# 104 gathers in place of 128 in an attentional factorization kernel, with TensorE working through pairs of units

## The chip, the cores and the metric

The kernel runs on one core of one Trainium2 chip. The metric is device time in microseconds (us) of one execution; lower is better. A kernel is run several times and the median is given. Every row shown further down comes from one profiled execution.

## The reference

512 samples, 26 categorical fields, an embedding table of 12,500 rows of 64 numbers for each field. For each sample, 26 rows are looked up, multiplied in all 325 pairs, scored, and pooled with softmax weights; 13 dense features are appended, the 77 features are normalised over the batch, and three dense layers follow.

```
embeds = emb_table[jnp.arange(F)[None, :], sx]            # (512, 26, 64)
bi = embeds[:, i1, :] * embeds[:, i2, :]                  # (512, 325, 64)
a = relu(einsum('bpd,da->bpa', bi, att_w_W) + att_w_b)    # 64 x 64 weights
scores = einsum('bpa,ao->bpo', a, att_d_W) + att_d_b      # (512, 325, 1)
att_out = sum(softmax(scores, axis=1) * bi, axis=1)       # (512, 64)
x = concatenate([att_out, dx], axis=-1)                   # (512, 77)
x = (x - mu) * rsqrt(var + EPS) * bn_gamma + bn_beta      # mean and variance over the 512 samples
x = relu(x @ w1 + b1); x = relu(x @ w2 + b2); x = relu(x @ w3 + b3)   # 256, 128, 64
out = sigmoid(x @ wf + bf)                                # (512,)
```

All is in 32-bit floats. Each pair weight multiplies the product of two embeddings, so the pooling is computed as the sum over i of e_i times the sum over j of w_ij e_j.

## The kernel before, in words

**Layout.** The 128 partitions are four quadrants of 32 (`C = 4`, `Q = 32`). A gather (L245, an indirect DMA that GpSimd issues) brings one embedding row of 64 numbers to each partition: quadrant c holds the 26 fields of one sample, and its rows 26 to 31 hold a second copy of fields 0 to 5. One gather so serves four samples, and 128 gathers serve 512. Four gathers make a *unit* of 16 samples (two half batches h, two kk, four c); there are 32 units u. The row numbers come from `sx`, loaded by SP's first DMA, wrapped and clipped by VectorE (L469 to L473), added to the field's base (L476, L478), turned by TensorE (L331) and cast to integers (L481, L482).

**One unit.** `turn(v)` (L258) transposes the unit's rows on TensorE, so that the 64 embedding numbers lie on partitions (h = 0 on 0 to 63, h = 1 on 64 to 127). ScalarE's `spread(v)` (L387, L388) copies the result to `emb_t` and extends it past 26 columns. VectorE's `products(v)` (L497, L499) forms the 325 pair products of 8 samples on each partition. `hidden(u, r)` (L273) multiplies them with the 64 x 64 weights in three rounds r of about 436 columns, into two halves of `z_ps` in turn; ScalarE's `relu(u, r)` (L395) empties a half. `scores(u, h)` (L287) multiplies with `att_d`, into one bank `s_ps` that collects a whole block of units.

**Blocks.** Units are grouped in blocks (8, 8, 8, 4, 4). When a block's scores are in, VectorE takes the maximum (L505, L507), ScalarE the exponentials (L403), VectorE scales them (L512 to L523), folds them to a 26 x 26 square (L526) and transposes 32 x 32 pieces (L533, `compact`). `diag_piece` (L189) copies the result to a block-diagonal tile `att_diag`, eight pieces for a block, half by ScalarE, half by VectorE. `pool_batch(q)` (L313) multiplies the embeddings of two units with it, and `pooling(q)` (L548, L552) finishes on VectorE. The first four blocks pool beside later units; the last block pools after everything else.

**Order.** Each engine's order is written out by hand. TensorE for unit u: turn of u + 1, `hidden` rounds 0 and 1, scores of u - 1, `hidden` round 2, one pooling batch where `POOL_AT` has one. ScalarE and VectorE follow the same list. Semaphores carry the waits; a wait on TensorE holds everything behind it. After the last unit come `keep_warm` matmuls (L327), which compute nothing that is used, the last block's softmax and pooling, the batch statistics (L562, L566), the normalisation and the dense layers (L364 to L378, L447, L623), the sigmoid (L458) and one output DMA by SP (L226).

The order of TensorE's unit is

```
for u in range(NU):
    for v in turns_at(u, 0): turn(v)
    hidden(u, 0)
    for v in turns_at(u, 1): turn(v)
    hidden(u, 1)
    if u > 0: scores(u - 1, 0); scores(u - 1, 1)
    hidden(u, 2)
    ...
    for q in POOL_AT.get(u, ()): pool_batch(q)
```

Of the kernel before, what the change touches and what calls it, by code (L numbers as in the profile page):

```python
# [14 lines left out]
H, C, K, T = 2, 4, 16, 4  # L15
# [9 lines left out]
NU = T * K // 2  # L25
# [5 lines left out]
PROD_RING, HID_RING = 3, 2  # L31

BLOCKS = ((0, 8), (8, 16), (16, 24), (24, 28), (28, 32))
LAST = len(BLOCKS) - 1
NQ = NU // 2
BATCH = 2 * 2 * C
FIRST_ROWS = 32
assert T * K * H * C == B and C * Q == 128 and H * D == 128 and NFULL + F // 2 == NPAIR


def afm_kernel(nc, dx, sx, table, att_w, att_wb, att_d, att_db, gamma, beta,
               w1, b1, w2, b2, w3, b3, wf, bf, out):
    with ExitStack() as ctx:
# [25 lines left out]
        dx_rows = sb("dx_rows", [128, T, FEA])  # L69

        sx_raw = sb("sx_raw", [128, C, F], I32)
        field_base = sb("field_base", [128, F], I32)
        sx_wrap = sb("sx_wrap", [128, C, F])
        sx_pos = sb("sx_pos", [128, C, F])
        sx_clip = sb("sx_clip", [128, C, F])
        rows_f = sb("rows_f", [128, C, Q])
        rows_all = sb("rows_all", [128, 128], I32)


        emb = sb("emb", [128, T * K, H, D])  # L80
# [7 lines left out]
        att_compact = sb("att_compact", [128, F, Q])  # L88
        att_diag = sb("att_diag", [128, 2, Q, C, F])
        pooled_i = sb("pooled_i", [128, 2, BATCH, F])  # L90
# [3 lines left out]
        bn_raw = sb("bn_raw", [FEA, T * H, 6])  # L94
# [22 lines left out]
        gathered = [sem(f"gathered{u}") for u in range(NU)]  # L117
# [13 lines left out]
        spread_ready = sem("spread_ready")  # L131
# [21 lines left out]
        WARM_GATHER, WARM_SOFTMAX, WARM_NORM = 12, 16, 18  # L153
        N_ATT, N_DENSE = 16 * 7, 16 * 13

        DX_AT = 2

        TURN_AT = {1: (0, 1), 2: (1, 1), 30: (29, 1), 31: (30, 1)}
        for v in range(3, 30):
            TURN_AT[v] = (v - 1, 0)  # L160

        def turns_at(u, place):
            return [v for v in range(1, NU) if TURN_AT[v] == (u, place)]

        def block_of(u):
            return next(b for b, (lo, hi) in enumerate(BLOCKS) if lo <= u < hi)

        def block_ended(u):
            return next((b for b, (_, hi) in enumerate(BLOCKS) if hi == u), None)


        POOL_AT = {}
        for b in range(LAST):
            lo, hi = BLOCKS[b]
            for i, q in enumerate(range(lo // 2, hi // 2)):
                POOL_AT.setdefault(hi + 4 + i if b < LAST - 1 else NU, []).append(q)
        LAST_Q = BLOCKS[LAST][0] // 2
        OWN_Q = BLOCKS[LAST - 1][0] // 2

        G_BANK = {OWN_Q: tr_ps[0][:, :], OWN_Q + 1: tr_ps[1][:, :], LAST_Q: z_ps[:, 0, :], LAST_Q + 1: z_ps[:, 1, :]}  # L180
        WARM_BANK = z_ps[:, 3, :]
# [4 lines left out]
        def diag_piece(copy, b, c, half, ready):  # L186
            part = 2 * (BLOCKS[b][1] - BLOCKS[b][0])
            quad, m = slice(Q * c, Q * (c + 1)), slice(half * part, (half + 1) * part)
            copy(att_diag[quad, b % 2, m, c, :], att_compact[quad, :, m].rearrange("p i m -> p m i")).then_inc(ready, 1)  # L189
# [4 lines left out]
        def _(sp):  # L194
            sp.dma_start(sx_raw[:, :, :], sx.rearrange("(g c) f -> g c f", c=C)).then_inc(sx_loaded, 16)
# [25 lines left out]
            for hh in range(2):  # L221
                sp.dma_start(dx_rows[:, 2 * hh:2 * hh + 2, D:FEA],
                             dx.rearrange("(t p) n -> p t n", p=128)[:, 2 * hh:2 * hh + 2, :]).then_inc(dense_loaded, 16)
# [6 lines left out]
        def _(pool):  # L230
# [7 lines left out]
            for n in range(T * K):  # L238
                for h in range(H):
# [3 lines left out]
                    elif g == FIRST_ROWS:  # L243
                        pool.wait_ge(rows_ready, 2)
# [6 lines left out]
        def _(pe):  # L251
# [25 lines left out]
            def scores(u, h):  # L277
# [13 lines left out]
                if h == 1:  # L291
                    mm.then_inc(scored, 1)
# [361 lines left out]
```

## Time and profile before

| | |
|---|---|
| median of 3 runs | 206.72 us (206.35 to 207.88) |
| the profiled execution | 206.78 us |
| its span, first to last instruction | 204.9 us |
| TensorE busy | 171.7 us (84%) |
| VectorE busy | 148.1 us (72%) |
| ScalarE busy | 128.6 us (63%) |
| GpSimd busy | 122.9 us (60%) |
| mean granted TensorE clock | 0.967 |

The span and the profiled time differ by 1.9 us, which lie outside the first and last instruction. Busy times are sums over the span and say nothing of order; matmuls are pipelined, so that TensorE's busy time counts overlaps only once and is not its peak rate. In the traces PE is TensorE, PEld its weight loads, DVE VectorE, ACT ScalarE, POOL GpSimd, and SPq the queue in which SP issues DMAs. A 32-bit matmul stands as two records. Times of rows in a timeline are counted from the span's start.

### The profile page before, as it was taken

The numbers are of one execution on the slowest core, as the hardware profiler recorded it, in microseconds if no ns is written. First come the engines' busy times: TensorE is split into PE (matmuls) and PEld (weight loads), VectorE is DVE, ScalarE is ACT, GpSimd is POOL, SyncE is SP. The second block draws the span as 40 slices with busy tenths as digits, with TensorE's granted clock in tenths as the row PEclk, the third lists the DMA queues.
The fourth block names the chain that finished last, engine by engine and source line by source line (L and its number), as shares of the span: only waits on it lengthen the run. The fifth ranks groups of instructions, "written<-read, shape, count | busy, mean of one in ns | idle before, by whom it ended". The sixth has DMA issues, their size and how long they took to land.

```text
span 204.9 us, 4202 instructions
## 1 busy us (share of the span) xinstructions
PE 171.7 (84%) x1721; PEld 72.1 (35%) x1721; DVE 148.1 (72%) x191; ACT 128.6 (63%) x200; POOL 122.9 (60%) x136
## 2 busy tenths in 40 slices
PE   2719889888887889999878879998798989993995
PEld 2602223222322223444222234442222333373991
DVE  5883587555568876888997776889977879586551
ACT  2004666766665997666669956667599678704243
POOL 2777777777777777777777777777777720000000
PEclk9965899999999999999999999999999999999799
DMA  0321111111111111111111111011110100000000
GB/s 17 67 32 29 30 26 26 30 26 26 29 26 29 33 28 24 30 26 29 26 29 26 26 29 26 26 30 28 29 28 21 32 16 5 0 3 0 0 0 4
DMA packets 6704, 4.84 MB, mean 24 GB/s; under 512 B 4303, under 2 KB 4636, under 8 KB 6685
## 3 DMA queue, kind: packets, MB, share of 16 engines
q0 software_dynamic: 4096, 4.20, 9.3%
q1 hardware_dynamic: 2588, 0.36, 1.2%
q8 instruction: 14, 0.23, 0.5%
q14 instruction: 6, 0.04, 0.1%
HBM read 4.55 MB, written 0.00 MB: 22 GB/s over the span
## 4 chain that ended last, share of the span: by engine, by line
POOL 42%; PE 22%; issue 18%; ACT 9%; DVE 5%; DMA 3%; ACTq 0%; DVEq 0%
POOL emb L245 42%; PE z_ps L273 8%; ACT hid L395 4%; PE s_ps L287 4%; ACT att_diag L189 3%; PE g_ps L313 2%; PE z_ps L327 2%; DMA emb<-in_L_rec_emb_table,rows_all 2%; PE z_ps L313 1%; DVE prod L497 1%; PE z_ps L364 1%; DMA sx_raw<-in_r_sx 1%; PE tr_ps L258 1%; ACT expd L403 1%; ACT emb_t L387 1%
## 5 line engine op out<-in xcount | busy, mean ns | idle before, releaser
L245 POOL DMA_INDIRECT emb<-in_L_rec_emb_table,rows_all x128 | 122.1, 954 | 41.9 <-issue 38.7
L395 ACT ACTIVATE hid<-z_ps,att_bias 128x872 f32<-128x872 f32 (+1 forms) x96 | 92.7, 986 | 44.0 <-PE z_ps L273 43.7
L497 DVE TENSOR_TENSOR prod<-tr_ps,emb_t 128x2496 f32<-128x2496 f32 x32 | 88.2, 2755 | 30.2 <-ACT emb_t L388 29.9
L273 PE MATMUL z_ps<-prod,att_w 64*64 64x436 f32 (+1 forms) x768 | 88.9, 557 | 6.7 <-DVE prod L499 5.4
L287 PE MATMUL s_ps<-hid,att_d_slide 128*32 128x325 f32 x512 | 41.6, 443 | 4.7 <-ACT expd L403 4.0
L273 PEld LDWEIGHTS z_ps<-prod,att_w 64*64 64x64 f32 x768 | 22.4, 134 | 45.5 <-issue 29.0
L287 PEld LDWEIGHTS s_ps<-hid,att_d_slide 128*32 128x32 f32 x512 | 13.7, 109 | 35.2 <-issue 17.1
L258 PE MATMUL tr_ps<-ident,emb 128*128 128x128 f32 x64 | 14.3, 306 | 12.5 <-DMA emb<-in_L_rec_emb_table,rows_all 12.5
L387 ACT COPY emb_t<-tr_ps 128x256 f32<-128x256 f32 x32 | 11.8, 369 | 14.3 <-PE tr_ps L258 14.1
L258 PEld LDWEIGHTS tr_ps<-ident,emb 128*128 128x128 f32 x64 | 6.6, 143 | 30.3 <-DMA emb<-in_L_rec_emb_table,rows_all 22.6
L189 ACT COPY att_diag<-att_compact 32x416 f32<-32x416 f32 (+1 forms) x20 | 15.4, 779 | 2.3 <-DVE att_compact L533 2.1
L548 DVE TENSOR_TENSOR pooled_i<-g_ps,emb_t 128x416 f32<-128x416 f32 x12 | 7.1, 588 | 9.6 <-PE g_ps L313 9.5
L327 PE MATMUL z_ps<-ident 128*128 128x128 f32 x92 | 12.9, 307 | 0.0
L327 PEld LDWEIGHTS z_ps<-ident 128*128 128x128 f32 x92 | 12.6, 222 | 0.3 <-issue 0.2
L313 PEld LDWEIGHTS g_ps<-att_diag,emb 128*64 128x64 f32 x192 | 8.8, 136 | 8.1 <-issue 7.5
L313 PE MATMUL g_ps<-att_diag,emb 128*64 128x104 f32 x192 | 11.2, 259 | 0.0
L552 DVE TENSOR_REDUCE pooled<-pooled_i 128x16 f32<-128x416 f32 x16 | 9.4, 586 | 0.5
L189 DVE COPY att_diag<-att_compact 32x416 f32<-32x416 f32 (+1 forms) x20 | 8.3, 454 | 0.3
L499 DVE TENSOR_TENSOR prod<-tr_ps,emb_t 128x104 f32<-128x104 f32 x32 | 8.2, 255 | 0.0
L388 ACT COPY emb_t<-tr_ps 128x48 f32<-128x48 f32 x32 | 6.6, 207 | 0.0
L484 DVE MEMSET att_diag<- 128x6656 f32 x1 | 5.6, 5605 | 1.3 <-issue 1.3
L403 ACT ACTIVATE expd<-s_ps,neg_max 128x325 f32<-128x325 f32 x5 | 2.7, 534 | 5.3 <-DVE neg_max L507 5.3
(69 smaller groups left out, 56.4 us busy)
## 6 DMA issues: line engine op xcount, KB each, us to landing
emb<-in_L_rec_emb_table,rows_all POOLq DMA_INDIRECT x128, 2.4
w_sb<-in_L_rec_w SPq DMA_DIRECT2D x1, 128.0 KB
w_sb<-in_L_rec_w SPq DMA_DIRECT2D x1, 77.0 KB
sx_raw<-in_r_sx SPq DMA_DIRECT2D x1, 52.0 KB, 1.8
b_sb<-in_L_rec_b SPq DMA_DIRECT2D x3, 0.5 KB
att_w<-in_L_rec_att_w_W SPq DMA_DIRECT2D x2, 16.0 KB, 2.1
att_bias<-in_L_rec_att_w_b SPq DMA_DIRECT2D x2, 0.2 KB, 2.3
att_d_slide<-in_L_rec_att_d_W SPq DMA_DIRECT2D x2, 0.2 KB, 2.3
```

Of the source, the lines that this page charges most:

```text
L189: copy(att_diag[quad, b % 2, m, c, :], att_compact[quad, :, m].rearrange("p i m -> p m i")).then_inc(ready, 1)
L245: nc.gpsimd.indirect_dma_start(emb[:, n, h, :], None, table.rearrange("f v d -> (f v) d"), bass.IndirectOffsetOnAxis(ap=rows_all[:, g:g + ...
L258: last = nc.tensor.transpose(tr_ps[v % 2][:, kk * 128:(kk + 1) * 128], emb[:, 2 * v + kk, :, :].rearrange("p h d -> p (h d)"), ident[:, :])
L273: mm = nc.tensor.matmul(z_ps[kk * A:(kk + 1) * A, 2 * (n % 2) + h, 0:width], att_w2[rows, :], cols[rows, kk, lo:lo + width], start=True, s ...
L287: mm = nc.tensor.matmul(s_ps[Q * c:Q * (c + 1), 0:NPAIR], att_d_slide[:, 2 * (K - 1 - w):2 * (K - 1 - w) + Q], hid[:, u % HID_RING, h, c * ...
L313: mm = nc.tensor.matmul(g_bank(q)[D * h:D * (h + 1), j * C * F:(j + 1) * C * F], emb[:, n, h, :], att_diag[:, b % 2, m, :, :].rearrange("p ...
L327: nc.tensor.matmul(bank[:, 0:128], ident[:, :], ident[:, :], start=True, stop=True)
L387: nc.scalar.copy(dst[:, :, 0:Q], src).then_inc(emb_t_ready, 1)
L395: nc.scalar.activation(hid[:, u % HID_RING, :, lo:lo + width], z_ps[:, 2 * (n % 2):2 * (n % 2) + 2, 0:width], ACT.Relu, bias=att_bias[:, : ...
L497: nc.vector.tensor_tensor(slot[:, :, 0:NFULL].rearrange("p x (s i) -> p x s i", i=F), left, right, ALU.mult).then_inc(prod_ready, 1)
L499: nc.vector.tensor_tensor(slot[:, :, NFULL:NPAIR], t[:, 0:X * Q].rearrange("p (x j) -> p x j", j=Q)[:, :, 0:F // 2], e[:, :, F // 2:F], AL ...
L552: nc.vector.tensor_reduce(pooled[:, q * BATCH:(q + 1) * BATCH], pooled_i[:, q % 2, :, :], AX.X, ALU.add).then_inc(pooled_done, 1)
```

## The change

The spare rows 26 to 31 of every quadrant, which held copies, now carry embedding rows of other samples. 26 gathers have 26 x 6 = 156 spare rows in a quadrant, room for 6 more samples of 26 fields. So 104 gathers bring 416 samples in the main rows (26 *main* units) and 96 in the spare rows (6 *extra* units, at places 7, 13, 19, 25, 29 and 31 of the 32).

- **Row numbers**: `sx` comes by five DMAs (three on SP, two on ScalarE's queue) and the field bases of the spare rows by four more on SP, from a tile that GpSimd makes; one VectorE add needs them all.
- **Turned back to rows**: after each main turn ScalarE copies the 48 spare columns to `extra_t` (`spread_extra`). For an extra unit it gathers 208 columns of them (`stage`), TensorE transposes them back (`unturn`), ScalarE copies the result to `emb` (`rows_again`), and the unit goes on as any other.
- **Pairs**: each engine's order is written for a pair p of units, with three places T, P and E in which turns and pooling batches stand.
- **Blocks** are now 6, 6, 6, 6, 4, 4. The diagonal pieces of the first four are issued as DMAs by SP, four for a block, those of the fifth are four copies, and `att_compact` is transposed into another element order.
- **The last block** has no diagonal tile: `pool_last` multiplies each quadrant's 26 rows alone (64 matmuls with 26 columns), and one multiply and one reduce of 832 elements follow.
- `dx` comes by 12 DMAs in place of 2, the output leaves by 8 in place of 1, and the 16 warming matmuls before the last pooling become 12.

```diff
-BLOCKS = ((0, 8), (8, 16), (16, 24), (24, 28), (28, 32))
+EXTRA_AT = (7, 13, 19, 25, 29, 31)
+MAIN_AT = tuple(v for v in range(NU) if v not in EXTRA_AT)
+NEEDS = tuple(s * UM + ((x + 1) * 2 * F - 1) // (2 * SPARE) for s in range(NS) for x in range(UE))
+BLOCKS = ((0, 6), (6, 12), (12, 18), (18, 24), (24, 28), (28, 32))
...
+        TURN_AT = {1: (0, "T"), 2: (0, "P"), 3: (0, "E"), 4: (1, "P"), 5: (1, "E"), 6: (2, "P"), 7: (2, "E")}
+        for v in range(8, NU):
+            TURN_AT[v] = (v // 2 - 1, "P" if v in EXTRA_AT else "T")
+        TURN_AT[NU - 1] = (NPOS - 2, "E")
+        UNTURN_AT = {v: (v // 2 - 1, "T") for v in EXTRA_AT}
+        UNTURN_AT[EXTRA_AT[0]], UNTURN_AT[NU - 1] = (2, "P"), (NPOS - 2, "P")
+        POOL_AT = {(6, "P"): [0], (7, "P"): [1], (8, "P"): [2], (9, "P"): [3], (10, "P"): [4], (11, "P"): [5],
+                   (12, "P"): [6], (13, "T"): [7], (13, "P"): [8], (14, "P"): [9], (15, "T"): [10], (15, "P"): [11]}
...
+        def diag_piece(copy, b, c, ready):
+            quad, m = slice(Q * c, Q * c + F), 4 * (BLOCKS[b][1] - BLOCKS[b][0])
+            copy(att_diag[quad, b % 2, 0:m, c, :], att_compact[quad, 0:m, :]).then_inc(ready, 16)
...
         def _(sp):
-            sp.dma_start(sx_raw[:, :, :], sx.rearrange("(g c) f -> g c f", c=C)).then_inc(sx_loaded, 16)
+            sp.dma_start(sx_raw[:, :, 0:F], sx[N_EXTRA:B, :].rearrange("(g c) f -> g c f", c=C)).then_inc(sx_loaded, 16)
+            for i in range(2):
+                sp.dma_start(sx_raw[i * KM:(i + 1) * KM, :, F:Q], extra_sx(i)).then_inc(sx_loaded, 16)
+            sp.wait_ge(base_made, 1)
+            for i in range(NS * H):
+                sp.dma_start(field_base[i * KM:(i + 1) * KM, F:Q],
+                             field_flat[:, :, :].rearrange("a e f -> a (e f)").rearrange("a (k q) -> a k q", q=SPARE)
+                             ).then_inc(base_loaded, 16)
...
+            for b in range(LAST - 1):
+                sp.wait_ge(compact_ready, b + 1)
+                if b == 0:
+                    sp.wait_ge(zeros_made, 6)
+                elif b > 1:
+                    sp.wait_ge(g_ready, BLOCKS[b - 1][0] // 2)
+                for c in range(C):
+                    diag_piece(sp.dma_start, b, c, diag_ready)
             sp.wait_ge(prob_ready, H)
...
+            def unturn(v):
+                pe.wait_ge(staged, EXTRA_AT.index(v) + 1)
+                pe.wait_ge(prod_ready, (v - 1) * 2)
+                for kk in range(2):
+                    last = nc.tensor.transpose(tr_ps[v % 2][:, kk * 128:(kk + 1) * 128],
+                                               extra_stage[:, kk, :, :].rearrange("p c j -> p (c j)"), ident[:, :])
+                last.then_inc(unturned, 1)
...
+            def pool_last():
+                lo, hi = BLOCKS[LAST]
+                pe.wait_ge(compact_ready, LAST + 1)
+                for n in range(2 * lo, 2 * hi):
+                    for h in range(H):
+                        m = 4 * (n // 2 - lo) + 2 * h + n % 2
+                        for c in range(C):
+                            j = (n - 2 * lo) * F
+                            mm = nc.tensor.matmul(z_ps[D * h:D * (h + 1), c, j:j + F], emb[Q * c:Q * c + F, n, h, :],
+                                                  att_last[Q * c:Q * c + F, :, m], start=True, stop=True)
+                mm.then_inc(g_ready, 1)
...
+            for p in range(NPOS):
+                u = 2 * p
                 hidden(u, 0)
                 hidden(u, 1)
                 if u > 0:
-                    scores(u - 1, 0)
-                    scores(u - 1, 1)
+                    scores(u - 1)
+                at_place(p, "T")
                 hidden(u, 2)
+                hidden(u + 1, 0)
+                at_place(p, "P")
+                if p == DX_PAIR:
+                    turn_dx()
+                hidden(u + 1, 1)
+                hidden(u + 1, 2)
+                scores(u)
+                at_place(p, "E")
+            scores(NU - 1)
+            for q in range(OWN_Q, LAST_Q):
                 pool_batch(q)
             keep_warm(WARM_SOFTMAX, WARM_BANK)
-            for q in range(LAST_Q, NQ):
-                pool_batch(q)
+            pool_last()
             keep_warm(WARM_NORM, WARM_BANK)
...
+            for p in range(NPOS):
+                for q in POOL_AT.get((p - 1, "P"), ()):
+                    if q != 9:
+                        pooling(q)
+                if block_ended(p) is not None:
+                    maxima(block_ended(p))
+                if block_ended(p - 1) is not None:
+                    weights(block_ended(p - 1))
+                    compact(block_ended(p - 1))
+                for q in POOL_AT.get((p, "T"), ()):
                     pooling(q)
+                for v in [v for v in range(1, NU) if TURN_AT[v][0] == p]:
+                    if v == NU - 1:
+                        pooling(9)
+                    products(v)
+            for c in range(C // 2, C):
+                dve.wait_ge(compact_ready, LAST)
+                diag_piece(nc.vector.tensor_copy, LAST - 1, c, diag_ready)
+            pooling(11)
             maxima(LAST)
+            pooling(OWN_Q)
             weights(LAST)
             compact(LAST)
+            pooling(OWN_Q + 1)
+            statistics(0)
+            pooling_last()
+            statistics(1)
```

## Rows read from the trace of the kernel before

**Rows 1.** Page, busy time of each engine in us, share of the span.

```profile
PE 171.7 (84%) x1721; PEld 72.1 (35%) x1721; DVE 148.1 (72%) x191; ACT 128.6 (63%) x200; POOL 122.9 (60%) x136
```

**Rows 2.** Timeline, GpSimd's gathers, first and last: start us, us, instruction.

```profile
4.80 1.10 POOL L245 DMA_INDIRECT emb<-in_L_rec_emb_table,rows_all  x1 [3.18 <-DVE rows_all L482]
...
164.63 0.94 POOL L245 DMA_INDIRECT emb<-in_L_rec_emb_table,rows_all  x1 [0.30 <-issue]
```

**Rows 3.** Waits, 23 to 123 us: TensorE's for gathers; then 123 to 181 us.

```profile
PE tr_ps L258 <- DMA emb<-in_L_rec_emb_table,rows_all: 9.8, 13, 1.1
...
PE s_ps L287 <- ACT expd L403: 1.9, 2, 1.0
```

**Rows 4.** Timeline, TensorE: turn of unit 0; then from turn 26 to turn 27.

```profile
11.37 0.55 PE L258 MATMUL tr_ps<-ident,emb 128*128 128x128 f32 x2 [2.52 <-DMA emb<-in_L_rec_emb_table,rows_all]
...
136.87 0.94 PE L313 MATMUL g_ps<-att_diag,emb 128*64 128x104 f32 x16
137.73 0.44 PE L258 MATMUL tr_ps<-ident,emb 128*128 128x128 f32 x2
138.10 1.70 PE L273 MATMUL z_ps<-prod,att_w 64*64 64x436 f32 x16
139.72 1.30 PE L287 MATMUL s_ps<-hid,att_d_slide 128*32 128x325 f32 x16
140.95 0.96 PE L273 MATMUL z_ps<-prod,att_w 64*64 64x432 f32 x8
141.84 0.44 PE L258 MATMUL tr_ps<-ident,emb 128*128 128x128 f32 x2
```

**Rows 5.** Timeline, SP's DMA issues at the start, and its last one.

```profile
0.75 0.39 SPq L195 DMA_DIRECT2D sx_raw<-in_r_sx  x1
...
2.40 0.60 SPq L198 DMA_DIRECT2D att_w<-in_L_rec_att_w_W  x1
...
203.33 0.27 SPq L226 DMA_DIRECT2D out_prob<-prob  x1
```

**Rows 6.** Timeline, VectorE's first add of the row numbers.

```profile
3.34 0.27 DVE L476 TENSOR_TENSOR rows_f<-sx_clip,field_base 128x104 f32<-128x104 f32 x1
```

**Rows 7.** Page, DMA issues: KB each, us from issue to landing.

```profile
att_bias<-in_L_rec_att_w_b SPq DMA_DIRECT2D x2, 0.2 KB, 2.3
```

**Rows 8.** Page, DMA queues: packets, MB, share of 16 engines' span.

```profile
q0 software_dynamic: 4096, 4.20, 9.3%
q1 hardware_dynamic: 2588, 0.36, 1.2%
```

**Rows 9.** Timeline, ScalarE: two rounds back to back.

```profile
97.90 1.86 ACT L395 ACTIVATE hid<-z_ps,att_bias 128x872 f32<-128x872 f32 x2 [0.51 <-PE z_ps L273]
```

**Rows 10.** Page, costliest groups: count | busy us, mean ns of one | idle before.

```profile
L497 DVE TENSOR_TENSOR prod<-tr_ps,emb_t 128x2496 f32<-128x2496 f32 x32 | 88.2, 2755 | 30.2 <-ACT emb_t L388 29.9
...
L387 ACT COPY emb_t<-tr_ps 128x256 f32<-128x256 f32 x32 | 11.8, 369 | 14.3 <-PE tr_ps L258 14.1
```

**Rows 11.** Timeline, TensorE after the last scores.

```profile
180.88 1.65 PE L313 MATMUL tr_ps<-att_diag,emb 128*64 128x104 f32 x32
182.45 3.84 PE L327 MATMUL z_ps<-ident 128*128 128x128 f32 x32
189.67 2.96 PE L313 MATMUL z_ps<-att_diag,emb 128*64 128x104 f32 x32 [3.38 <-ACT att_diag L189]
```

**Rows 12.** Timeline, VectorE after the last scores.

```profile
184.10 0.48 DVE L505 TENSOR_REDUCE neg_max<-s_ps 128x1 f32<-128x325 f32 x1
...
186.55 1.04 DVE L533 STREAM_TRANSPOSE att_compact<-att_skew 128x832 f32<-128x832 f32 x1
...
192.69 0.59 DVE L548 TENSOR_TENSOR pooled_i<-z_ps,emb_t 128x416 f32<-128x416 f32 x1
```

**Rows 13.** Busy time by stretch: PE, PEld, DVE, ACT, POOL, granted clock, DMA share, GB/s.

```profile
180.00:186.00 6.00, 6.00 (x79) 5.20 (x72) 4.29 (x13) 0.62 (x2) 0.00 (x0) 1.00 0.01 3
...
190.00:193.00 3.00, 3.00 (x35) 2.83 (x32) 1.49 (x3) 0.92 (x1) 0.00 (x0) 0.60 0.00 0
```

More of the change, by code:

```diff
@@ L404, in exponentials, with at_place @@
                                      accum_out=denom[:, 0:1]).then_inc(exp_done, 1)
-            def diagonal(b, c, half):
-                if c == 0 and half == 0:
-                    act.wait_ge(compact_ready, b + 1)
-                    act.wait_ge(zeros_made, 5)
-                    if b > 1:
-                        act.wait_ge(g_ready, BLOCKS[b - 1][0] // 2)
-                diag_piece(nc.scalar.copy, b, c, half, diag_ready)
+            def at_place(p, place):
+                for v in at(TURN_AT, p, place):
+                    spread(v)
+                    if v not in EXTRA_AT:
+                        spread_extra(v)
+                for v in at(UNTURN_AT, p, place):
+                    rows_again(v)
+                for v in at(STAGE_AT, p, place):
+                    stage(v)
@@ L434, in _ @@
+                if block_ended(p) is not None:
+                    exponentials(block_ended(p))
                 relu(u, 2)
-            exponentials(LAST)
-            act.wait_ge(compact_ready, LAST + 1)
-            act.wait_ge(g_ready, OWN_Q)
-            for c in range(C // 2):
-                for half in range(2):
-                    diag_piece(nc.scalar.copy, LAST, c, half, spread_ready)
+                relu(u + 1, 0)
+                at_place(p, "P")
+                relu(u + 1, 1)
@@ L442, in _ @@
+                relu(u + 1, 2)
+                at_place(p, "E")
+            act.wait_ge(compact_ready, LAST)
+            for c in range(C // 2):
+                diag_piece(nc.scalar.copy, LAST - 1, c, diag_ready)
+            exponentials(LAST)
             act.wait_ge(bn_step, 1)
@@ L550, in pooling @@
                                         ALU.mult).then_inc(g_used, 1)
                 dve.wait_ge(g_used, q + 1)
[L552 removed]
+                first, step = column(2 * q), column(2 * q + 1) - column(2 * q)
+                base = pooled[:, first:first + 1]
+                dst = bass.AP(base.tensor, base.offset, [list(base.ap)[0], [step, 2], [1, X]])
+                nc.vector.tensor_reduce(dst, half.rearrange("p (u x) i -> p u x i", x=X), AX.X, ALU.add).then_inc(pooled_done, 1)
```

364 lines of the change are left out of this document (195 added, 169 removed).

## The prediction

> **What bounds the kernel now.** I read the busy shares first, then GpSimd's timeline, then the waits, then TensorE's timeline. TensorE is busiest with 84%, GpSimd with 60% [rows 1], yet GpSimd's queue paces the kernel: its 128 gathers start every (164.63 - 4.80) / 127 = 1.26 us without a hole [rows 2], so a unit of four takes 5.0 us, and TensorE waits for gathers 13 times between 23 and 123 us, 9.8 us in all [rows 3]. The reader should see how thin that bound is. A unit without a pooling batch costs TensorE 141.84 - 137.73 = 4.11 us, in which it never stops; a batch adds 137.73 - 136.87 = 0.86 us, which makes 4.97 us [rows 4], the pace of the gathers. Fewer gathers therefore uncover TensorE almost at once. The last scores end at 180.88 (the next batch starts there), and a tail of 204.9 - 180.9 = 24.0 us follows [rows 11].
>
> **The start, later by 2.8 us.** Before the row-number add SP issues one DMA (0.75); now seven, three for `sx` and four for the field bases, before the `att` loads. At up to 0.60 us an issue [rows 5] the seventh starts at 0.75 + 6 x 0.60 = 4.35 and lands 2.3 us later [rows 7], at 6.65. From the add's start to the first gather it was 4.80 - 3.34 = 1.46 us [rows 2, 6], some 0.15 less with one add for two: first gather at 7.9, a shift of 3.1. With 0.39 us an issue it would be 0.75 + 2.34 + 2.3 + 1.3 = 6.7, a shift of 1.9. I take 2.8, as most issues in that queue are of the longer kind. ScalarE's two `sx` DMAs end before the seventh. The `att` loads move back by 3.6 us, and so does all behind them in SP's queue; the last `att` load, 3.7 us further on, is there before unit 0's products. The 10 added `dx` DMAs (6 us) end near 20, before `turn_dx` at about 45. All that is free.
>
> **The loop.** Gathers bind up to turn 11 only. Its data are main unit 10's: turn 0 was at 11.37, ten units later is 11.4 + 40 x 1.26 = 61.7, plus 2.8 = 64.5. Reckoning the pairs from turn 0 with the durations of rows 4, TensorE arrives there at about 63, later than in the old order because unit 1's products now start behind two rounds of unit 0. From there on every third to fifth unit needs no gather, so the data run ahead and TensorE's own work counts. Left at 64.5: 21 turns x 0.37 = 7.8; 70 rounds of (1.62 + 0.89) / 3 = 0.84 make 58.6; 24 scores x 1.23 = 29.5; 12 batches x 0.86 = 10.3; 5 `unturn` at a turn's 0.37 = 1.9 (the first is earlier). Sum 108.1 us.
>
> Do the others keep up? ScalarE empties two rounds in 1.86 us, 0.9 from start to start [rows 9], so a pair's six take 5.4; each unit's copy of 0.37 [rows 10] and the short ones, with `spread_extra` and a third of `stage` and `rows_again`, some 1.9: 7.3 of TensorE's 2 x 4.11 + 0.86 = 9.1 us. It also loses 18 of its 20 diagonal copies. VectorE's pair is two products of 2.76 us and their short parts, 6.0 [rows 10], a pooling 1.2 and a third of a block's 3.5 us of softmax work [rows 12]: 8.4. In the new order the block's exponentials have a whole round and more before the next block's first scores, so those stalls (1.9 us in two, rows 3) go; next late is the z half bank behind the two spreads at T. I put 1.0 us on what remains. Last scores end at 64.5 + 108.1 + 1.0 = 173.6, against 180.9: **-7.3 us**.
>
> **The tail, term by term.** (a) Last scores to last pooling's start was 189.67 - 180.88 = 8.8 us, with two poolings ahead of the maximum, then the last block's diagonal copies, until 189.67 [rows 11, 12]. Now the maximum comes at once, one pooling of 1.2 us hides the exponentials, and weights and `compact` (3.5 us from maximum to its end before) finish at about +4.6; but TensorE has two batches from +0.3 (after the four diagonal copies) and 24 warm records at 3.84 / 32 = 0.12 us, to +5.1. That is -3.7. If the warm matmuls did not cover, it would be 0.5 less. (b) `pool_last` has 64 matmuls, 128 records, for 32. A batch in the loop takes 0.86 us for 16, 0.054 each [rows 4], the two at 180.88 1.65 for 32, at a granted clock of 1.00; the last two took 2.96, 0.092 each, at 0.60, after 3.4 us in which TensorE stood still [rows 11, 13]. Now it does not stand still, so 0.054 x 128 = 6.9 us: **+3.9**. No row has 26 columns. From below, if columns decide, 0.054 x 26 / 104 x 128 = 1.7 us; from above, 0.092 x 128 = 11.8. I take 6.9 since the weights are as wide (64) as in the nearest row and each record brings its own. (c) One multiply and one reduce of 832 elements against 0.59 us each for the last batch of 416 [rows 12]: double, +1.1. (d) Eight output DMAs for one: seven more issues on SP between 0.27 and 0.60 us [rows 5], middle 0.44: **+3.1**; ends 1.9 and 4.2.
>
> Two rules of the Trainium skill bear on (b). TensorEngine Tiling (Instruction Overhead) says a matmul carries some 60 cycles and one of 1 column lasts as long as one of 60, so tiling should not cut a dimension that is already small; that speaks against 26 columns in eight tiles, and alone would make an estimate of 128 x 60 / 2.4 GHz = 3.2 us, a total 3.7 us lower than mine. TensorE: Matmul & The Clock Gate (LDWEIGHTS) prices a load by its columns, 64 / 1.2 = 53 ns, which the row's 0.054 us agrees with.
>
> **Sum.** -7.3 - 3.7 + 3.9 + 1.1 + 3.1 = -2.9 us. The profiled execution took 206.78 us (span 204.9), the median is 206.72, so **203.9 us**. A difference of under 1%, 204.7 to 208.8, I call no change, since a measurement of this kernel can't tell it from none.
>
> **Costed at nothing.** The diagonals' DMAs hide behind pairs. Block 3 has the least time: `compact` about 3 us into pair 13, batch 9 at place P of pair 14: 10.3 - 3.0 + 5.3 = 12.6 us. Its four DMAs have 4 x 26 x 24 = 2,496 runs of 104 bytes. SP's packets took 1.2% x 16 x 204.9 / 2,588 = 15 ns, the gathers' 9.3% x 16 x 204.9 / 4,096 = 74 ns [rows 8]. On 16 engines that is 2.3 or 11.5 us, with issue 2.4 and landing 2.3 together 7.0 or 16.2. I take 15 ns, since they are SP's. The strided `compact` may take longer than 1.04 us [rows 12] within VectorE's slack of 0.7 us a pair; only the last, which keeps the old order, is uncovered. For the packets the Trainium skill (DMA: Bandwidth & Descriptors, Why small descriptors are slow) says the penalty of small ones is HBM's alone and copies within SBUF are free of it, which is on the side of the 15; no row here has such a copy.
>
> **Rivals.**
> - *Columns decide in `pool_last`* (b at 1.7): 198.7 us. For: eight tiles in different quadrants and halves can run beside each other, and the rounds' four do in rows 4. Against: 0.054 us is hardly more than the streaming of 104 columns on two tiles leaves for weights, and each small matmul has a load. The page's 60 cycles would put it at 200.2. Chance 0.10.
> - *TensorE does not run through.* From turn 25 to the end the old kernel's units had stalls for products, relu and exponentials; some of them may be latency that pairs don't cure. At 0.2 us a unit for 21 units it is +4.2 - 1.0: 207.1, no change: the gathers never were more than a cover over TensorE. Chance 0.18.
> - *The tail is cold.* If TensorE stops before `pool_last` (a late `compact`), it runs at the 0.60 clock row's rate: +4.9, 208.8. Chance 0.12.
> - *Block 3's diagonal is late; slower.* 26 partitions don't divide by 16; on 13 engines at 74 ns the packets take 14.2 us, with issue and landing 18.9, so batch 9 waits 6.3 us, TensorE with all rounds behind it, ScalarE and VectorE after it: 210.2. It decides from about 12.6 us on and turns the sign at 17.5. For: thousands of small runs where there were none, on engines that also carry the gathers, which could land later around turn 11. Against: the 15 ns. Chance 0.14.
> - That the gathers go from 128 to 104 can't fail, the instructions are counted; it just may not matter, which is the second rival.
>
> **Numbers.** Forecast 0.46, of which 0.08 ends above 204.7; columns 0.10; stalls 0.18 (0.02 of it slower); cold 0.12 (half slower); diagonal 0.14 (0.12 slower). Faster 0.38 + 0.10 = 0.48; slower 0.02 + 0.06 + 0.12 = 0.20; no change 0.32. Range: down to 199.5, which takes in the 60-cycle value's neighbourhood and a short start, leaving about 0.08; up to 209.5, the cold tail and half of the diagonal rival, leaving 0.10.
>
> **What would show it.** First gather near 7.6 and the last before 139; waits for gathers gone after turn 11; turn-to-turn of 4.1 and 5.0 us from there; the last scores near 173.6; `pool_last` 6.9 us at a full clock; VectorE's last pair of pooling instructions 2.3 us; eight issues after the sigmoid, about 3 us. It is wrong if TensorE waits in the loop for relu, products or the diagonals by more than 1 us in total, if a gather lands late after 65 us, or if the tail from the last scores is not near 28.4 us.

## The result, and the profile after

The changed kernel takes 200.92 us (median of 4 runs, 200.88 to 201.18), against 206.53 us of the kernel before beside it: a ratio of 0.9728, 95% interval 0.9669 to 0.9786. That is 5.6 us less, where the forecast was 2.8 us less: the sign is right and the size is twice the forecast, though the time lies in the range. The profiled execution has a span of 199.1 us, 5.8 less than before.

The chain that ended last in the kernel before, by engine, and then the busy times and the same chain of the changed kernel:

```profile
POOL 42%; PE 22%; issue 18%; ACT 9%; DVE 5%; DMA 3%; ACTq 0%; DVEq 0%
...
PE 166.5 (84%) x1821; PEld 72.6 (36%) x1821; DVE 144.2 (72%) x170; ACT 119.7 (60%) x222; POOL 99.6 (50%) x113
...
PE 56%; POOL 20%; issue 8%; DVE 4%; SPq 2%; DMA 2%; ACT 1%; DVEq 0%
```

TensorE, with 56% of the chain for 22%, has taken GpSimd's place, which fell from 42% to 20%. The seven DMAs ahead of the row numbers, and the first gather (timelines of SP and GpSimd, start and length in us):

```profile
0.74 1.07 SPq L232 DMA_DIRECT2D sx_raw<-in_r_sx  x1
1.88 0.99 SPq L234 DMA_DIRECT2D sx_raw<-in_r_sx  x2
2.91 3.19 SPq L237 DMA_DIRECT2D field_base<-field_flat  x4
...
8.70 1.10 POOL L318 DMA_INDIRECT emb<-in_L_rec_emb_table,rows_all  x1 [6.84 <-DVE rows_all L604]
```

The base DMAs (the last four of the seven) take 0.80 us of SP's queue each, and the first gather is at 8.70, 3.9 us later than before [rows 2]. TensorE's loop: turns 8 and 9, turns 10 and 11 (each two turns in one row, x4), and a stretch further on:

```profile
55.44 0.68 PE L334 MATMUL tr_ps<-ident,emb 128*128 128x128 f32 x4
...
64.50 0.99 PE L334 MATMUL tr_ps<-ident,emb 128*128 128x128 f32 x4
...
117.38 0.65 PE L334 MATMUL tr_ps<-ident,emb 128*128 128x128 f32 x4
117.96 1.69 PE L357 MATMUL z_ps<-prod,att_w 64*64 64x432 f32 x16
119.58 0.93 PE L394 MATMUL g_ps<-att_diag,emb 128*64 128x104 f32 x16
120.44 1.69 PE L357 MATMUL z_ps<-prod,att_w 64*64 64x436 f32 x16
122.06 1.30 PE L371 MATMUL s_ps<-hid,att_d_slide 128*32 128x325 f32 x16
```

The row at 64.50 is 0.3 us longer than its like: turn 11's wait for its gather, and no later turn waits for one. From 66 to 171 us TensorE is busy 104.6 of 105 us at a granted clock of 1.00 (busy time by stretch: PE, PEld, DVE, ACT, POOL, granted clock, DMA share, GB/s):

```profile
66.00:120.00 54.00, 53.63 (x596) 20.31 (x588) 46.10 (x47) 42.52 (x81) 40.75 (x44) 1.00 0.20 37
120.00:171.00 51.00, 50.98 (x596) 20.91 (x594) 44.12 (x52) 38.07 (x66) 14.15 (x15) 1.00 0.13 22
```

The tail, after the last scores, which answers to [rows 11, 12] and the last of [rows 5]; TensorE, VectorE, SP, and SP's waits (total us, times, longest):

```profile
170.92 0.93 PE L394 MATMUL tr_ps<-att_diag,emb 128*64 128x104 f32 x16
171.69 0.88 PE L394 MATMUL g_ps<-att_diag,emb 128*64 128x104 f32 x16
172.50 2.94 PE L421 MATMUL tr_ps<-ident 128*128 128x128 f32 x24
175.37 1.48 PE L409 MATMUL z_ps<-att_last,emb 26*64 26x26 f32 x128
176.78 4.29 PE L421 MATMUL tr_ps<-ident 128*128 128x128 f32 x36
...
176.94 0.68 DVE L704 BATCH_NORM_STATS2 bn_raw<-feat 77x6 f32<-77x224 f32 x2
177.54 1.00 DVE L685 TENSOR_TENSOR pooled_i<-z_ps,emb_t 128x832 f32<-128x832 f32 x1
178.58 1.02 DVE L690 TENSOR_REDUCE pooled<-pooled_i 128x32 f32<-128x832 f32 x1
...
188.83 1.33 SPq L291 DMA_DIRECT2D out_prob<-prob  x2
190.20 4.25 SPq L295 DMA_DIRECT2D out_prob<-prob  x6
...
SPq L67 <- DMA out_prob<-prob: 4.2, 1, 4.2
```

The 128 records of `pool_last` (64 matmuls, two records each) take 176.78 - 175.37 = 1.41 us. The last sigmoid ends at 188.80, and the output still needs 10.3 us. The two profiles part like this, (a) to (d) being the prediction's terms of the tail:

| stretch | before, us | after, us | difference | forecast |
|---|---|---|---|---|
| start to end of the last scores | 180.9 | 170.9 | -10.0 | -7.3 |
| to the last pooling's start (a) | 8.8 | 4.4 | -4.3 | -3.7 |
| the last pooling on TensorE (b) | 2.9 | 1.4 | -1.5 | +3.9 |
| to the end of the last reduce (c) | 1.3 | 2.8 | +1.5 | +1.1 |
| to the end of the last sigmoid | 9.4 | 9.2 | -0.2 | 0 |
| to the end of the span (d) | 1.6 | 10.3 | +8.7 | +3.1 |
| sum | 204.9 | 199.1 | -5.8 | -2.9 |

Two errors of 5.4 and 5.6 us, in (b) and (d), cancel each other by luck; what makes the total differ from the forecast is the loop, by 2.7 us. The experiments take up (b), (d), the loop and the start.

### The profile page after: what moved, and what is told of

Same layout as the page of the kernel before. It is cut to its first block, busy times and chain, and to the rows that moved or that the text cites. A ratio compares the mean times of both kernels' runs of the same rounds, so it can differ in the third digit from the quotient of the medians.

```text
span 199.1 us, 4433 instructions
## 1 busy us (share of the span) xinstructions
PE 166.5 (84%) x1821; PEld 72.6 (36%) x1821; DVE 144.2 (72%) x170; ACT 119.7 (60%) x222; POOL 99.6 (50%) x113
## 3 DMA queue, kind: packets, MB, share of 16 engines
q1 hardware_dynamic: 13647, 1.40, 5.5%
## 4 chain that ended last, share of the span: by engine, by line
PE 56%; POOL 20%; issue 8%; DVE 4%; SPq 2%; DMA 2%; ACT 1%; DVEq 0%
PE z_ps L357 28%; POOL emb L318 20%; PE s_ps L371 15%; PE g_ps L394 5%; PE tr_ps L334 4%; DMA emb<-in_L_rec_emb_table,rows_all 1%; SPq L237 1%; PE z_ps L468 1%; DMA field_base<-field_flat 1%; PE tr_ps L394 1%; PE tr_ps L342 1%; DVE pooled_i L670 1%; PE z_ps L482 1%; SPq L232 1%; DVE pooled L690 1%
## 5 line engine op out<-in xcount | busy, mean ns | idle before, releaser
L318 POOL DMA_INDIRECT emb<-in_L_rec_emb_table,rows_all x104 | 98.5, 947 | 38.2 <-issue 31.4
L520 ACT ACTIVATE hid<-z_ps,att_bias 128x872 f32<-128x872 f32 (+1 forms) x96 | 89.8, 987 | 35.9 <-PE z_ps L357 35.7
L623 DVE TENSOR_TENSOR prod<-tr_ps,emb_t 128x2496 f32<-128x2496 f32 x32 | 88.1, 2754 | 24.9 <-ACT extra_t L499 12.8
L357 PE MATMUL z_ps<-prod,att_w 64*64 64x436 f32 (+1 forms) x768 | 85.2, 557 | 9.4 <-DVE prod L625 8.0
L357 PEld LDWEIGHTS z_ps<-prod,att_w 64*64 64x64 f32 x768 | 24.4, 135 | 47.1 <-issue 29.5
L491 ACT COPY emb_t<-tr_ps 128x208 f32<-128x208 f32 x32 | 10.8, 339 | 19.4 <-PE tr_ps L334 19.4
L662 DVE STREAM_TRANSPOSE att_compact<-att_skew 128x832 f32<-128x832 f32 x5 | 9.0, 1796 | 0.2
L492 ACT COPY emb_t<-tr_ps 128x96 f32<-128x96 f32 x32 | 8.2, 258 | 0.0
L421 PE MATMUL tr_ps<-ident 128*128 128x128 f32 x60 | 7.2, 278 | 0.0
L631 DVE TENSOR_REDUCE neg_max<-s_ps 128x1 f32<-128x325 f32 x6 | 3.0, 496 | 5.7 <-PE s_ps L371 5.7
L421 PEld LDWEIGHTS tr_ps<-ident 128*128 128x128 f32 x60 | 6.8, 192 | 0.2
```

The costliest lines, as they stand in the source:

```text
L318: nc.gpsimd.indirect_dma_start(emb[:, 2 * v + kk, h, :], None, table.rearrange("f v d -> (f v) d"), bass.IndirectOffsetOnAxis(ap=rows_all[ ...
L357: mm = nc.tensor.matmul(z_ps[kk * A:(kk + 1) * A, 2 * (n % 2) + h, 0:width], att_w2[rows, :], cols[rows, kk, lo:lo + width], start=True, s ...
L421: nc.tensor.matmul(bank[:, 0:128], ident[:, :], ident[:, :], start=True, stop=True)
L491: nc.scalar.copy(dst[:, :, 0:F], src[:, :, 0:F]).then_inc(emb_t_ready, 1)
L492: nc.scalar.copy(dst[:, :, F:FW], src[:, :, 0:FW - F]).then_inc(emb_t_ready, 1)
L520: nc.scalar.activation(hid[:, u % HID_RING, :, lo:lo + width], z_ps[:, 2 * (n % 2):2 * (n % 2) + 2, 0:width], ACT.Relu, bias=att_bias[:, : ...
```

## The experiments

### `pool_last`: tiles or columns

`same_tile`, the loops of `pool_last` turned round:

```diff
-                for n in range(2 * lo, 2 * hi):
-                    for h in range(H):
-                        for c in range(C):
+                for h in range(H):
+                    for c in range(C):
+                        for n in range(2 * lo, 2 * hi):
```

> The changed kernel with the loops of pool_last turned round, so that 16 records in a row use the same tile of TensorE (quadrant c, half h) where the changed kernel goes from tile to tile; the same 128 records of 26 columns, which took 1.41 us there, 0.011 us each. Theory A (the tiles take their weights and columns at the same time, so that the 0.054 us a record that I priced is hidden eightfold): 0.04 to 0.054 us each, 5 to 7 us in all, the kernel 4 to 5 us slower. Rival B (few columns alone make a record cheap): still about 1.4 us.

207.93 us in one run (before: 206.75). TensorE's timeline:

```profile
175.87 7.57 PE L409 MATMUL z_ps<-att_last,emb 26*64 26x26 f32 x128
183.36 6.03 PE L421 MATMUL tr_ps<-ident 128*128 128x128 f32 x36
```

The same 128 records take 7.49 us instead of 1.41. The average of 0.059 us a record mixes two clocks, however. Busy times by stretch, with the granted clock as third number from the end:

```profile
176.00:180.00 4.00, 4.00 (x89) 4.00 (x88) 1.91 (x6) 0.00 (x0) 0.00 (x0) 1.00 0.00 0
181.00:187.00 6.00, 6.00 (x44) 5.95 (x44) 2.94 (x7) 0.30 (x2) 0.00 (x0) 0.50 0.00 0
```

The clock fell at 180.2 us, while these records ran; in the changed kernel it is 1.00 in both stretches. By the trace's start times, 94 records start in the 4.4 us before it fell, 0.047 us each: 0.058 from one to the next inside a tile, and about 0.03 around each change of tile. The other 34 take 3.1 us at the lower clock, with 0.107 inside a tile. At full clock all 128 would so take about 6.0 us (an estimate, 128 x 0.047). That is within theory A's 5 to 7 us, more than four times the changed kernel's 1.41, and rival B is refuted. The other 1.5 us are the clock's, and so is the length of the warming matmuls behind them, 6.03 instead of 4.29 us; this is largely why the total lost 7.0 us where theory A said 4 to 5.

`wide`, 104 columns in each matmul:

```diff
-    z_ps[D * h:D * (h + 1), c, j:j + F], emb[...], att_last[Q * c:Q * c + F, :, m], ...
+    z_ps[D * h:D * (h + 1), c, 0:4 * F], emb[...], att_last[Q * c:Q * c + F, :, 4 * (m // 4):4 * (m // 4) + 4], ...
```

> The changed kernel with 104 columns instead of 26 in each of pool_last's matmuls (four times the work, into places that the pooling then misreads, so the result is another); tiles in turn as in the changed kernel. Theory A (what a record costs there is its 64 columns of weights and its place in a tile, and the eight tiles stream beside each other): 0.054 x 2 / 8 = 0.0135 us a record, about 1.7 us where 26 columns took 1.41. Rival B (columns alone decide the time): four times 1.41 = 5.6 us, the kernel 4 us slower.

200.79 us in one run, and on TensorE:

```profile
175.30 1.90 PE L409 MATMUL z_ps<-att_last,emb 26*64 26x104 f32 x128
177.12 4.29 PE L421 MATMUL tr_ps<-ident 128*128 128x128 f32 x36
```

1.82 us, 0.014 a record, as theory A said. Four times the columns cost 0.4 us. So neither few columns nor small matmuls as such make it cheap; the order from tile to tile does. Inside one tile, at full clock, a record costs 0.058 us, near my price of 0.054. What in the order does it stays open in part: with the quadrant of the weights the part of `z_ps` that is written changes too (both are `c`), and no run changes one without the other.

### The output's DMAs

`one_out`, one contiguous DMA, the order made by the sigmoid:

```diff
-                nc.scalar.activation(prob[:, h * BH:(h + 1) * BH], z_ps[0:1, h, 0:BH], ACT.Sigmoid, ...)
+                for dst, src in pieces:      # main samples, and three pieces of extra ones, in the output's order
+                    nc.scalar.activation(dst, src, ACT.Sigmoid, ...)
...
+            sp.dma_start(out.rearrange("(a n) -> a n", a=1), prob[:, :]).then_inc(stored, 16)
```

> The changed kernel, but the sigmoid writes its results in the order of the output (four pieces for each half instead of one instruction), and SP sends them with one DMA of 2 KB instead of eight, six of which had runs of 4 bytes. Theory A (the eight output DMAs cost what the profile shows between the last sigmoid's end and the span's end, 199.1 - 188.8 = 10.3 us, against 1.6 us before): the end after the last sigmoid falls to about 1.6 us, three more short instructions of some 0.25 us stand on ScalarE, so -8 us, 193 us in all. Rival B (the sending is mostly a fixed cost of any output after this kernel, or the time goes with SP's queue and not with the pieces): under 3 us gained, 198 us or more.

192.89 us, ratio to the kernel before 0.9332 (0.9296 to 0.9368). ScalarE's and SP's last rows:

```profile
187.76 1.69 ACT L580 ACTIVATE prob<-z_ps,bf_sb 1x208 f32<-1x208 f32 x8
...
189.47 0.26 SPq L288 DMA_DIRECT2D out_prob<-prob  x1
```

The last sigmoid ends at 189.45 and the span at 191.0, so the output costs 1.6 us again, and the six added sigmoid pieces 0.6. Theory A holds.

`eight_runs`, eight DMAs of 256 contiguous bytes:

```diff
+            for i in range(8):
+                sp.dma_start(out[64 * i:64 * (i + 1)].rearrange("(a n) -> a n", a=1), prob[:, 64 * i:64 * (i + 1)]).then_inc(stored, 16)
```

> The changed kernel with its eight output DMAs made of one run of 256 bytes each; the output is in the changed kernel's internal order, so samples stand in other places. Theory A (two costs of about equal size: eight issues of 0.7 us each, and 4.2 us of landing after the last of them that come from runs of 4 bytes): issues of 0.3 to 0.6 us and about 1.3 us to land, 4 to 5.5 us after the last sigmoid instead of 10.3, so about 195.5 us. Rival B (the number of DMAs decides, whatever their runs): within 1 us of the changed kernel. Rival C (the 4-byte runs decide all): about 193 us, as with one DMA.

194.13 us in one run:

```profile
188.77 2.30 SPq L289 DMA_DIRECT2D out_prob<-prob  x8
...
SPq L67 <- DMA out_prob<-prob: 0.8, 1, 0.8
```

0.29 us an issue, and 0.8 us to land; the span ends at 192.3, 3.5 us after the last sigmoid. So of the 8.7 us that the output added, seven more issues are 1.9, and how the eight cut up the output is 6.8: 3.3 in the issues, which take 0.70 us each in the changed kernel, and 3.4 in the landing, 4.2 us instead of 0.8. The result lies between A, whose 4 to 5.5 us after the sigmoid it misses by 0.5, and C, whose 193 us it misses by 1.1; the number of DMAs by itself (B) is refuted.

Packets in SP's queue over the output, in the changed kernel (186 to 199.2 us) and in `eight_runs` (186 to 192.4 us):

```profile
q1 hardware_dynamic: 128, 0.00, 0.5%
...
q1 hardware_dynamic: 16, 0.00, 0.2%
```

Of the 128 packets, 124 have 4 bytes. Long issues don't need them, though: the first two output DMAs of the changed kernel, each with two runs of 416 bytes, take 0.69 and 0.60 us, as much as the six with 4-byte runs (0.64 to 0.74). More than one run is enough here. Nor is the landing the packets' own time: the trace has the last of them at 195.2 us, each takes about 0.01 us, and SP goes on only at 198.7. In `eight_runs` and `one_out` it goes on 0.35 us after the last packet. What the 3.5 us in between are, no run shows.

### The loop: gathers or order

`old_order104`, the kernel before with 24 gathers left out:

```diff
+def row_of(n):
+    return n - 2 if n // 2 in EXTRA_AT else n
...
             for n in range(T * K):
+                if n // 2 in EXTRA_AT:
+                    continue
...
-                pe.wait_ge(gathered[v], 2 * H * 16)
+                pe.wait_ge(gathered[row_of(2 * v) // 2], 2 * H * 16)
```

> The kernel before with 24 of its gathers left out: units 7, 13, 19, 25, 29 and 31 use the embedding rows of the unit ahead of them, so 96 samples get another's result. Old start, old order of single units, old diagonal copies, old tail. Theory A (GpSimd's pace of 1.25 us a gather was the bound, and TensorE's 4.11 or 4.97 us a unit is the next): last scores near 171 instead of 180.9, so about 197 us. Rival B (without the order of pairs the old order's stalls for exponentials, relu and diagonal copies come to the front as soon as gathers don't pace it): last scores not before 177, 203 us or more.

201.69 us, ratio 0.9755 (0.9693 to 0.9817). The last scores end at 176.3, just where the two theories part: A's 171 is missed, B's 177 too. What TensorE waited for between 23 and 175 us (total, times, longest):

```profile
PE s_ps L296 <- ACT expd L412: 3.9, 4, 1.0
PE z_ps L282 <- ACT hid L404: 3.7, 6, 0.8
...
PE tr_ps L267 <- DMA emb<-in_L_rec_emb_table,rows_all: 2.0, 2, 1.3
PE z_ps L282 <- DVE prod L508: 1.6, 3, 0.7
```

Fewer gathers alone bring 180.9 - 176.3 = 4.6 us, where the changed kernel's loop brings 10.0. The three waits for ScalarE and VectorE above make 9.2 us, and 0.7 more (for a relu ahead of the last scores) come at 175 us. Most of these 9.9 us are not new: in the kernel before, waits of the same kinds make 7.0 us between 23 and 181 us, 4.0 of them for exponentials. What the gathers had covered is the 2.9 us more, most of it waits for relu.

`gathers128`, the changed kernel with 24 dummy gathers:

```diff
+                if v - 1 in EXTRA_AT or v == 30:
+                    x = EXTRA_AT.index(v - 1)
+                    for i in range(4):
+                        nc.gpsimd.indirect_dma_start(spill[:, 4 * x + i, :], None, table.rearrange("f v d -> (f v) d"), ...)
```

> The changed kernel with 24 more gathers, four ahead of the unit behind each extra unit, into a tile that nobody reads; all else as in the changed kernel, its result too. Theory A (the number of gathers is what the loop gained by): main unit 30 is turned no sooner than 8.7 + 124 x 1.26 + 3 = 168 us instead of 154.1, and the kernel is 14 us slower, 215 us. Rival B (the order of pairs and the moved diagonals made the loop shorter, whatever GpSimd does): under 5 us slower.

216.15 us in one run, 15.2 more than the changed kernel, and the last scores end at 185.4, 14.5 later. Between 36 and 185 us TensorE waits for gathers (total, times, longest):

```profile
PE tr_ps L349 <- DMA emb<-in_L_rec_emb_table,rows_all: 12.1, 7, 3.2
```

Theory A holds: with 128 gathers the new order is worth nothing, it is even 4.6 us behind the old at the last scores, and its first gather is 3.9 us later. So the order pays only with fewer gathers, and fewer gathers pay in full only with the order.

`diag_copies`, the diagonals back on ScalarE and VectorE:

```diff
-            for b in range(LAST - 1):
-                sp.wait_ge(compact_ready, b + 1)
-                ...
-                for c in range(C):
-                    diag_piece(sp.dma_start, b, c, diag_ready)
+            def diagonal(b):                # ScalarE, c = 0, 1; VectorE likewise c = 2, 3
+                ...
+                for c in range(C // 2):
+                    diag_piece(nc.scalar.copy, b, c, diag_ready)
```

> The changed kernel with the diagonals of the first four blocks copied again by ScalarE and VectorE (two pieces each a block, after compact) instead of SP's 16 DMAs. Theory A (ScalarE has room in a pair, 7 of 9 us busy, and pairs keep a round's distance): within 1 us of the changed kernel. Rival B (the waits for relu of 0.4 and 0.8 us behind each diagonal copy that the old order shows, 3.7 us in the run with 104 gathers and the old order, come from the copies and come back): 3 us slower or more.

201.14 us, ratio 0.9768 (0.9739 to 0.9797), against 0.9728 of the changed kernel in another comparison; both spans are 199.1. ScalarE's two pieces of a block stand at 70.34, 1.45 us, and TensorE's waits from 36 to 171 us are those of the changed kernel to the tenth:

```profile
PE z_ps L347 <- DVE prod L625: 1.4, 2, 0.9
PE z_ps L347 <- ACT hid L510: 1.3, 2, 0.9
```

Theory A holds: the order of pairs takes the diagonal copies without a wait. In the old order they may well be what made the relus late. In `old_order104` all six waits for relu ahead of a round stand behind such copies (ScalarE's copies at 65.66 and 67.41, TensorE's wait before 69.24; copies at 70.43 and 72.44, the wait before 74.41; and so on in the next two blocks). No run takes the copies out of the old order.

### The start

`base_one`, one DMA for the field bases:

```diff
-        field_flat = sb("field_flat", [1, EXTRA, F], I32)
+        field_flat = sb("field_flat", [1, NS * H * EXTRA, F], I32)
...
-            for i in range(NS * H):
-                sp.dma_start(field_base[i * KM:(i + 1) * KM, F:Q], ...)
+            sp.dma_start(field_base[0:NG, F:Q], ...)
```

> The changed kernel with the spare rows' field bases brought by one DMA of 104 partitions instead of four of 26, from a tile of four copies that GpSimd makes; three issues of 0.8 us leave SP's queue ahead of the row numbers. Theory A (the whole start hangs on that queue, and the loop's first pairs are a chain from the first gather): first gather at about 6.4 us instead of 8.7, the kernel 2 to 2.4 us faster. Rival B (the loop is held by something later, such as TensorE's clock or the gather at turn 11, and gives the start's gain back): under 1 us.

198.77 us, ratio 0.9641 (0.9614 to 0.9667). The first gather is at 6.71, 2.0 us sooner; the last scores end at 169.02, 1.9 sooner, the span at 196.9, 2.2 sooner. All of it comes through, so theory A holds for the start, if with 2.0 us for 2.3 at the first gather.

`best`, both repairs together:

> The changed kernel with both repairs, one DMA for the field bases and one output DMA with the sigmoid in the output's order. They lie at the two ends of the kernel and share no engine at the same time, so their gains should add: 192.9 us less what the single base DMA brings (2 to 2.4 us by theory A, under 1 by rival B), 190.5 to 191 us or 192 and more.

190.96 us, ratio 0.9231 (0.9199 to 0.9263): the two gains add, 200.92 - 8.0 - 2.2 = 190.7. `warm_start` asks what holds the loop, the chain from unit 0 or the gather of turn 11:

```diff
-            keep_warm(WARM_GATHER, z_ps[:, 0, :])
+            keep_warm(WARM_GATHER + 10, g_ps[:, :])
             pe.wait_ge(rows_ready, 2)
             turn(0)
+            keep_warm(15, g_ps[:, :])
...
                 hidden(u, 2)
+                if p == 0:
+                    keep_warm(9, g_ps[:, :])
                 hidden(u + 1, 0)
```

> The kernel with both repairs, and 34 more warming matmuls at the start: 10 ahead of unit 0's turn, 15 behind it, 9 ahead of unit 1's first round, in a bank that nobody uses yet, so that TensorE does not stand idle and its granted clock (0.56 to 0.59 between 12 and 32 us in the run with one base DMA) stays up. Theory A (turn 11 waits for its gather in any case, so what the first rounds gain is given back there): the rounds take 0.8 instead of 1.6 us, turn 10 comes 2 to 4 us sooner, turn 11 waits that much longer, and the kernel is within 0.7 us of 191.0. Rival B (the start is one chain from the first gather to the end, as the run with one base DMA suggests): 2 to 4 us faster, 187 to 189 us.

> The kernel with both repairs again, to stand on the same chip beside the one with the warm start: 191 us by both theories.

190.85 us, ratio 0.9221 (0.9174 to 0.9268), beside 191.03 us, 0.9233 (0.9185 to 0.9282): no difference. TensorE's mean clock is 1.00 instead of 0.96, and its first rounds take 0.81 instead of 1.6 us. Turns 9, 10 and 11 with the warm start:

```profile
52.90 0.44 PE L324 MATMUL tr_ps<-ident,emb 128*128 128x128 f32 x2 [1.44 <-DMA emb<-in_L_rec_emb_table,rows_all]
...
61.24 0.44 PE L324 MATMUL tr_ps<-ident,emb 128*128 128x128 f32 x2
63.12 0.44 PE L324 MATMUL tr_ps<-ident,emb 128*128 128x128 f32 x2 [1.44 <-DMA emb<-in_L_rec_emb_table,rows_all]
```

and turns 8 and 9 (in one row), 10 and 11 without it:

```profile
53.11 0.69 PE L324 MATMUL tr_ps<-ident,emb 128*128 128x128 f32 x4
...
62.17 0.44 PE L324 MATMUL tr_ps<-ident,emb 128*128 128x128 f32 x2
62.93 0.44 PE L324 MATMUL tr_ps<-ident,emb 128*128 128x128 f32 x2 [0.32 <-DMA emb<-in_L_rec_emb_table,rows_all]
```

Turn 8 starts 2.1 us sooner with the warm start (51.02), but turn 9 then waits 1.44 us for its gather, where it had not waited before. Turn 10 came only 0.9 us sooner (I had expected 2 to 4), and turn 11 waited 1.1 us longer. So theory A holds in that the gathers take the gain back, but turn 9 takes more of it than turn 11. Why one base DMA paid in full is now plain as well, since it moved the gathers themselves and not only TensorE.

## Why the prediction was right in sign and off in size

The steps with a wrong mechanism are (b) and (d). They lie on either side by nearly the same amount, so that the tail came out at 28.2 us where I had put 28.4: luck. The total missed by 3.0 us, because the loop's terms were too dear, by 2.7 us at the last scores, and because of (a). There the mechanism was right and the sizes were off.

**Start.** Forecast 2.8 us later, measured 3.9. I priced the seven issues at 0.60 us at most; the four for the field bases took 0.80 each, the first 1.07. That the shift goes into the total unreduced is shown by the single base DMA.

**Loop, up to turn 11.** Right in the mechanism: turn 11 waits for its gather, no later one does. Forecast at 64.5, it starts at about 65.0, and with the first gather 1.1 us later than forecast that is 0.6 us sooner than my count of gathers gives.

**Loop, from turn 11.** Forecast 108.1 + 1.0 = 109.1 us, measured 170.9 - 65.0 = 105.9. Three terms were too dear. I charged 0.84 us a round, with the 0.89 us of the old order's third round; the six rounds of a pair now take some 1.62 + 1.66 + 1.62 us, 0.82 each: 1.4 us over 70 rounds. I charged 0.37 for each turn, but two in a row take 0.58 to 0.59 together: 1.4 us in nine places. And I left 1.0 us for stalls, of which 0.4 came (one wait for relu at 67.5). Together these make 3.4 us, near the 3.2 that are to be explained. The claim that exponentials would not stall in the order of pairs is right: the old order lost 3.9 us to them with the same gathers, the new one nothing. The rival that TensorE would not run through is refuted for the new order; in the old one such waits were 9.9 us with the same number of gathers.

**(a).** Forecast -3.7, measured -4.3. The diagonal's copies for the fifth block, 26 partitions, were done 0.3 us before the last scores ended instead of 0.3 after (ScalarE's two begin at 169.53 and take 1.10 us, to 170.63), so both batches and the warm matmuls came sooner. Part is a slip in the sum: 0.3 us, two batches of 0.86 and 24 warm records of 0.12 us end at +4.9, not at the +5.1 that I wrote.

**(b), the step that failed.** "I take 6.9 since the weights are as wide (64) as in the nearest row and each record brings its own." Measured 1.41 us. The row priced a batch whose matmuls all use the 128 rows and go between two halves. In `pool_last` the next record is in another quadrant; `same_tile` gives 0.058 us at full clock for the very same records when it is not, and `wide` shows that columns hardly matter. I had named eight tiles beside each other as an argument for the rival only, and left it out of my own sum. The rival "columns decide" had nearly the right time for this term, 1.7, and the wrong reason. Of the two rules of the Trainium skill, the 60 cycles of TensorEngine Tiling (Instruction Overhead), 3.2 us by its figure, is contradicted by 0.011 us a record on tiles in turn. The LDWEIGHTS price in the Trainium skill's TensorE: Matmul & The Clock Gate, 53 ns, is near the 0.058 us inside one tile at a granted clock of 1.00, and not the 0.107 us at 0.50. The same page's Part 3 on packing says what I should have put beside it: a weight load runs beside a matmul in flight only when it goes to another row group. `pool_last` walks over the row groups, `same_tile` stays in one for 16 records; the traces agree with it, though they don't tell it from the change of `z_ps` named above.

**(c).** Forecast +1.1, measured +1.5. The two instructions take 1.00 + 1.02 us, as priced; they start 0.76 us after TensorE's end, as the statistics of 224 samples of each half ahead of them on VectorE end only then, because TensorE was done 5.5 us sooner than I had thought.

**(d), the second failure.** Forecast +3.1, measured +8.7. I counted issues, at up to 0.60 us, put nothing on a longer landing, and did not look at what each DMA writes: six of the eight scatter single numbers of 4 bytes, the other two have two runs each. With one whole run in each, the eight cost 1.9 us more than one, my lower end; the cutting up costs the other 6.8, half of it in the issues and half in the landing. DMA: Bandwidth & Descriptors in the Trainium skill (Rules for kernel authors) says that a last dimension that isn't contiguous makes one descriptor for each element. The trace agrees, as far as packets show descriptors: 128 packets, 124 of them of 4 bytes, for the eight DMAs.

**The diagonals' DMAs.** Costed at nothing, and they cost nothing: the only wait for one of them on TensorE is a weight load's, 0.2 us, once. SP's packets took 5.5% x 16 x 199.1 / 13,647 = 12.8 ns by the page's row

```profile
q1 hardware_dynamic: 13647, 1.40, 5.5%
```

which agrees with the 15 ns that I took. It is also in line with what the Trainium skill (DMA: Bandwidth & Descriptors, Why small descriptors are slow) says of copies within SBUF, that they don't suffer from small pieces. The rival of a late diagonal is refuted (its turn of the sign, though, was at 12.6 + 2.9 = 15.5 us and not at 17.5, which is where "slower" would begin), and so is that of a cold tail: the stretch of `pool_last` ran at a granted clock of 1.00.

## What to carry to other kernels

A bound that barely hides another one is lifted in full only together with the order of the work under it: here fewer gathers alone gave 4.6 us at the last scores, the new order alone lost time, and both gave 10.0. Before one prices small matmuls by the nearest row, one asks whether neighbours use the same part of TensorE; before one reads such a price out of an experiment, one looks at the granted clock in it; before one prices a DMA by its issue, one counts the contiguous runs it writes. A change that reorders data should put the order right where a compute engine writes it anyway, and not in the last DMAs, which nothing covers.

## What the runs showed of the hardware that I had not expected

- Small matmuls (26 rows, 64 weight columns, 26 columns) on eight tiles in turn take 0.011 us a record with their weight loads; on one tile 16 times in a row they start every 0.058 us at a granted clock of 1.00, and every 0.107 at 0.50. With 104 columns on eight tiles it is 0.014 us.
- The granted clock fell from 1.00 to 0.50 while TensorE was busy without a gap, with those records on one tile (`same_tile`, 180.2 us).
- Eight output DMAs from one partition with one 256-byte run each are issued in 0.29 us each, and have landed 0.8 us after the last issue. With two runs of 416 bytes in two of them and 4-byte runs in six it is 0.70 us and 4.2 us; the two alone take 0.69 and 0.60 us to issue.
- `compact` (VectorE's transpose of 32 x 32 pieces) takes 1.80 us in the first five blocks, where it writes in strides of 104 bytes, and 1.04 in the last, where it doesn't. The loop hides it: TensorE waits for nothing of VectorE's from 66 to 171 us.

```profile
165.07 1.80 DVE L662 STREAM_TRANSPOSE att_compact<-att_skew 128x832 f32<-128x832 f32 x1
...
174.09 1.04 DVE L657 STREAM_TRANSPOSE att_last<-att_skew 128x832 f32<-128x832 f32 x1
```
